# One of four drive products of a selective scan moved from VectorE to GpSimd

## The diff under test

For the last of every four states (k = 3) GpSimd makes the drive, into a buffer m_db in SBUF, from a copy m_bs of the spread B. TensorE spreads that B into psum_c, between C of state 0 and C of state 1, after the gather that follows C of state 0; ScalarE copies it out behind the decay of state 0; GpSimd makes the product behind its weighing of state 0. The decay of state 3 is written into psum_d, where the drive of state 1 was, together with its zeros at the image edges; the scan of state 3 takes its decays from psum_d and its drives from SBUF. The pitch of four states becomes the loop body on all four engines. Number and size of the matmuls stay as they are.

```diff
@@ -121,6 +121,7 @@
         m_da = part(0, 2, 2, N)
         m_h, m_hc = part(6 * N, 2, N), part(10 * N, 2, N)
         m_y = part(12 * N, 2, N)
+        m_bs, m_db = part(4 * N, N), part(5 * N, N)
         m_z_tanh = part(12 * N, 2, N)
 
         room2 = sb("room2", [P, 10 * N])
@@ -339,6 +340,7 @@
             pool.wait_ge(sem("m_log"), 2)
             pool.wait_ge(sem("m_da_edge"), 2)
             pool.sem_inc(sem("m_hc"), 4)
+            pool.sem_inc(sem("m_db"), 1)
             pool.tensor_tensor(m_dt[:, 1], m_log[:, 1], m_exp[:, 1], ALU.add).then_inc(sem("m_dt"), 1)
             pool.wait_ge(sem("m_dt"), 2)
             pool.tensor_tensor(m_dtx[:, 1], m_dt[:, 1], m_xs[:, 1], ALU.mult).then_inc(sem("m_dtx"), 1)
@@ -351,9 +353,16 @@
                 pool.wait_ge(sem("m_summed"), n + 1)
                 pool.tensor_tensor(m_hc[:, k % 2], m_h[:, k % 2], m_cs[k], ALU.mult).then_inc(sem("m_hc"), 1)
 
-            with pool.Fori(0, 2 * DS // 4) as i:
-                for k in range(4):
-                    weigh(i * 4 + k, k)
+            def drive_here(q, d):
+                pool.wait_ge(sem("m_bs"), q + 1)
+                pool.tensor_tensor(m_db, m_dtx[:, d], m_bs, ALU.mult).then_inc(sem("m_db"), 1)
+
+            for d in range(2):
+                with pool.Fori(d * DS // 4, (d + 1) * DS // 4) as i:
+                    for k in range(4):
+                        weigh(i * 4 + k, k)
+                        if k == 0:
+                            drive_here(i, d)
 
 
             for h in range(2):
@@ -499,21 +508,34 @@
             act.wait_ge(sem("m_dt"), 2)
             act.wait_ge(sem("m_a"), 1)
 
-            def decay(n, d, k):
+            def decay(q, n, d, k):
                 act.wait_ge(sem("m_c_psum"), n + 1)
                 act.wait_ge(sem("m_hc"), n + 1)
                 act.activation(m_cs[k], PC[:, :], ACT.Copy).then_inc(sem("m_cs"), 1)
                 act.wait_ge(sem("m_h"), n + 1)
                 lo, hi = (1, HW) if d == 0 else (0, HW - 1)
-                act.activation(m_da[:, d, k % 2].rearrange("p (b l) -> p b l", l=HW)[:, :, lo:hi],
+                decays = m_da[:, d, k % 2]
+                if k == 3:
+                    edge = HW - hi if d == 0 else HW - 1
+                    by_image = (lambda a: a.rearrange("p (b l) -> p b l", l=HW)[:, :, edge:edge + 1])
+                    act.activation(by_image(PD[:, :]), by_image(decays), ACT.Copy)
+                    decays = PD[:, :]
+                act.activation(decays.rearrange("p (b l) -> p b l", l=HW)[:, :, lo:hi],
                                m_dt[:, d].rearrange("p (b l) -> p b l", l=HW)[:, :, lo:hi],
                                ACT.Exp, scale=m_a[:].rearrange("p d s -> p (d s)")[:, bass.ds(n, 1)])\
                    .then_inc(sem("m_da"), 1)
 
+            def copy_drive(q):
+                act.wait_ge(sem("m_bs_psum"), q + 1)
+                act.wait_ge(sem("m_db"), q + 1)
+                act.activation(m_bs, PC[:, :], ACT.Copy).then_inc(sem("m_bs"), 1)
+
             for d in range(2):
                 with act.Fori(0, DS // 4) as i:
                     for k in range(4):
-                        decay(i * 4 + (d * DS + k), d, k)
+                        decay(i + d * DS // 4, i * 4 + (d * DS + k), d, k)
+                        if k == 0:
+                            copy_drive(i + d * DS // 4)
 
             def experts(m):
                 for h in range(2):
@@ -809,24 +831,30 @@
             dve.wait_ge(sem("m_dtx"), 1)
             dve.wait_ge(sem("m_dt"), 2)
 
-            def drive(n, d, slot):
-                dve.wait_ge(sem("m_b_psum"), n + 1)
-                dve.wait_ge(sem("m_h"), n + 1)
-                dve.tensor_tensor((PA, PD)[slot][:, :], m_dtx[:, d], (PA, PD)[slot][:, :], ALU.mult)\
-                   .then_inc(sem("m_drive"), 1)
-
-            def scan(n, d, slot):
+            def drive(q, k, d):
+                bank = (PA, PD)[k % 2][:, :]
+                dve.wait_ge(sem("m_b_psum"), q * 3 + (k + 1))
+                dve.wait_ge(sem("m_h"), q * 4 + (k + 1))
+                dve.tensor_tensor(bank, m_dtx[:, d], bank, ALU.mult).then_inc(sem("m_drive"), 1)
+
+            def scan(q, k, d):
                 order = slice(None) if d == 0 else slice(None, None, -1)
-                dve.wait_ge(sem("m_da"), n + 1)
-                dve.wait_ge(sem("m_drive"), n + 1)
-                dve.wait_ge(sem("m_hc"), n + 3)
-                dve.tensor_tensor_scan(m_h[:, slot, order], m_da[:, d, slot, order], (PA, PD)[slot][:, order], 0.0,
-                                       ALU.mult, ALU.add).then_inc(sem("m_h"), 1)
-
-            def states(n, d, slots=(0, 1)):
-                for slot in slots:
-                    drive(n + slot, d, slot)
-                    scan(n + slot, d, slot)
+                bank = (PA, PD)[k % 2][:, order]
+                dve.wait_ge(sem("m_da"), q * 4 + (k + 1))
+                if k == 3:
+                    dve.wait_ge(sem("m_db"), q + 2)
+                    decays, drives = bank, m_db[:, order]
+                else:
+                    dve.wait_ge(sem("m_drive"), q * 3 + (k + 1))
+                    decays, drives = m_da[:, d, k % 2, order], bank
+                dve.wait_ge(sem("m_hc"), q * 4 + (k + 3))
+                dve.tensor_tensor_scan(m_h[:, k % 2, order], decays, drives, 0.0, ALU.mult, ALU.add).then_inc(sem("m_h"), 1)
+
+            def states(q, d, ks=range(4)):
+                for k in ks:
+                    if k < 3:
+                        drive(q, k, d)
+                    scan(q, k, d)
 
             def output(d):
 
@@ -838,13 +866,14 @@
                     dve.wait_ge(sem("m_y_sum"), n)
                     dve.scalar_tensor_tensor(y, y, 0.5, m_z[:, d, columns(h)], ALU.mult, ALU.mult).then_inc(sem("m_y"), 1)
 
-            with dve.Fori(0, DS // 2) as i:
-                states(i * 2, 0)
+            with dve.Fori(0, DS // 4) as i:
+                states(i, 0)
             dve.wait_ge(sem("m_dtx"), 2)
-            states(DS, 1)
+            states(DS // 4, 1, range(2))
             output(0)
-            with dve.Fori(1, DS // 2) as i:
-                states(i * 2 + DS, 1)
+            states(DS // 4, 1, range(2, 4))
+            with dve.Fori(DS // 4 + 1, DS // 2) as i:
+                states(i, 1)
             output(1)
             dve.wait_ge(sem("m_res"), 1)
             for h in range(2):
@@ -1275,20 +1304,28 @@
             pe.sem_inc(sem("m_summed"), 2)
             pick = cst("pick")
 
-            def spread(n, s, d, slot, first=False):
-                pe.wait_ge(sem("m_h"), n + 1)
+            def across(dst, s, d):
                 for h in range(2):
-                    last = pe.matmul((PA, PD)[slot][:, h * 512:(h + 1) * 512], pick[:, bass.ds(s, 1)].to_broadcast([P, P]),
+                    last = pe.matmul(dst[:, h * 512:(h + 1) * 512], pick[:, bass.ds(s, 1)].to_broadcast([P, P]),
                                      m_bc[:, d, h * 512:(h + 1) * 512], start=True, stop=True)
-                last.then_inc(sem("m_b_psum"), 1)
+                return last
+
+            def spread(q, k, d, first=False):
+                n, s = q * 4 + k, (q - d * DS // 4) * 4 + k
+                if k < 3:
+                    pe.wait_ge(sem("m_h"), n + 1)
+                    across((PA, PD)[k % 2], s, d).then_inc(sem("m_b_psum"), 1)
                 if first:
                     pe.wait_ge(sem("m_z"), 2)
+                elif k == 1:
+                    pe.wait_ge(sem("m_bs"), q + 1)
                 else:
                     pe.wait_ge(sem("m_cs"), n)
-                for h in range(2):
-                    last = pe.matmul(PC[:, h * 512:(h + 1) * 512], pick[:, bass.ds(s + DS, 1)].to_broadcast([P, P]),
-                                     m_bc[:, d, h * 512:(h + 1) * 512], start=True, stop=True)
-                last.then_inc(sem("m_c_psum"), 1)
+                across(PC, s + DS, d).then_inc(sem("m_c_psum"), 1)
+
+            def spread_early(q, d):
+                pe.wait_ge(sem("m_cs"), q * 4 + 1)
+                across(PC, (q - d * DS // 4) * 4 + 3, d).then_inc(sem("m_bs_psum"), 1)
 
             def gather(n, slot, first, last_one):
                 pe.wait_ge(sem("m_hc"), n + 5)
@@ -1299,23 +1336,28 @@
                 return last
 
 
-            for n in range(3):
-                spread(n, n, 0, n % 2, n == 0)
+            for k in range(3):
+                spread(0, k, 0, k == 0)
+                if k == 0:
+                    spread_early(0, 0)
             for d in range(2):
-                n0 = d * DS
-                spread(n0 + 3, 3, d, 1)
+                n0, q0 = d * DS, d * DS // 4
+                spread(q0, 3, d)
                 if d == 1:
                     pe.wait_ge(sem("m_y_sum"), 2)
                 gather(n0, 0, True, False)
-                with pe.Fori(0, (DS - 4) // 2) as i:
-                    spread(i * 2 + (n0 + 4), i * 2 + 4, d, 0)
-                    gather(i * 2 + (n0 + 1), 1, False, False)
```

(12 more changed lines are left out.)

## The program it belongs to

```python
dt = softplus(dbc[..., :DT_RANK] @ dt_proj_w.T + dt_proj_b)
Bm = dbc[..., DT_RANK:DT_RANK + D_STATE]
Cm = dbc[..., DT_RANK + D_STATE:]
A = -jnp.exp(A_log)
dA = jnp.exp(dt[..., None] * A)                       # decay
dBu = dt[..., None] * Bm[:, :, None, :] * xs[..., None]   # drive
_, hs = jax.lax.associative_scan(combine, (dA, dBu), axis=1)   # h = dA * h + dBu
y = jnp.einsum('blds,bls->bld', hs, Cm) + xs * Dvec
```

## Baseline

| what | value |
|---|---|
| median time of three runs | 526.09 us |
| profiled execution, its time / its span | 527.04 us / 525.3 us |
| busy: PE, VectorE, GpSimd, ScalarE | 388.0, 342.2, 199.5, 167.5 us |
| scan stage (first scan to last), us from the span's start | 142.7 to 261.0 |
| VectorE busy from 160 to 180 us | 18.85 of 20 us |
| GpSimd, PE, ScalarE busy there | 13.77, 15.76, 11.65 us |
| granted clock 141-150, 150-160, 160-210, 210-220, 220-261 us | 0.50, 0.84, 1.00, 0.66, 1.00 |

### Its profile

How to read it: one execution, slowest core, us unless ns; L and a number is a source line. 1 busy time by engine, 2 the same in 40 slices (tenths; PEclk the granted TensorE clock), 3 DMA queues, 4 the chain that set the end, 5 groups by cost and what they waited for, 6 DMA issues and landing times.

```text
span 525.3 us, 4976 instructions
## 1 busy us (share of the span) xinstructions
PE 388.0 (74%) x1590; PEld 206.0 (39%) x1590; DVE 342.2 (65%) x702; ACT 167.5 (32%) x251; POOL 199.5 (38%) x166
## 2 busy tenths in 40 slices
PE   3989974479387876878767996468798393856994
PEld 1358851233032332323245442154555172344442
DVE  3174535356899999999854269565456788574356
ACT  2266422038655555356301001211443100501000
POOL 4085940315366666466626002531344402230000
PEclk9979995577569999799975998555569577555998
DMA  8400000000000000000000000000000000000000
GB/s 350 181 1 1 2 2 0 0 0 2 0 0 0 0 0 0 0 0 0 0 2 0 0 1 0 1 0 0 2 0 2 0 1 1 0 0 1 0 1 20
DMA packets 1460, 7.50 MB, mean 14 GB/s; under 512 B 288, under 2 KB 672, under 8 KB 928
## 3 DMA queue, kind: packets, MB, share of 16 engines
q1 hardware_dynamic: 1440, 7.24, 3.5%
HBM read 6.98 MB, written 0.26 MB: 14 GB/s over the span
## 4 chain that ended last, share of the span: by engine, by line
PE 26%; DVE 21%; issue 7%; POOL 4%; ACT 2%; DVEq 0%; POOLq 0%; PEldq 0%
PE psum_a L1392 3%; PE psum_b L1392 3%; POOL ln_r L249 2%; DVE room L1055 2%; PE psum_d L1424 2%; DVE ln_out L762 2%; DVE ln_stats L742 2%; PE psum_a L1339 2%; DVE ln_aff L932 1%; PE psum_c L1470 1%; DVE psum_a L815 1%; DVE psum_d L815 1%; PE psum_d L1359 1%; PE psum_d L1408 1%; PE psum_c L1408 1%
## 5 line engine op out<-in xcount | busy, mean ns | idle before, releaser
L352 POOL TENSOR_TENSOR room<-room 128x1024 f32<-128x1024 f32 x32 | 75.4, 2355 | 45.7 <-DVE room L823 40.2
L1296 PE MATMUL psum_b<-room,pack_g 128*128 128x512 f32 x128 | 63.3, 620 | 5.8 <-POOL room L352 3.1
L242 POOL TENSOR_SCALAR ln_ve<-ln_mv 128x4 f32<-128x4 f32 x24 | 6.2, 259 | 146.5 <-DVE ln_mv L745 146.4
L505 ACT ACTIVATE room<-psum_c 128x1024 f32<-128x1024 f32 x32 | 32.7, 1023 | 54.8 <-PE psum_c L1289 54.7
L1339 PE MATMUL psum_a<-pack_g,ln_out 128*64 128x128 f32 (+1 forms) x48 | 13.7, 428 | 38.6 <-DVE ln_out L762 38.6
L823 DVE TENSOR_TENSOR_SCAN room<-room,psum_a 128x1024 f32<-128x1024 f32 x16 | 36.6, 2287 | 4.0 <-DVE psum_a L815 2.7
L823 DVE TENSOR_TENSOR_SCAN room<-room,psum_d 128x1024 f32<-128x1024 f32 x16 | 36.6, 2287 | 3.0 <-DVE psum_d L815 2.9
L1296 PEld LDWEIGHTS psum_b<-room,pack_g 128*128 128x128 f32 x128 | 25.2, 199 | 29.4 <-issue 16.9
L508 ACT ACTIVATE room<-room,m_a 128x1020 f32<-128x1020 f32 x32 | 36.4, 1136 | 0.0
L281 POOL TENSOR_TENSOR room<-room 128x768 f32<-128x768 f32 x8 | 22.6, 2838 | 20.7 <-ACT room L420 14.2
L249 POOL TENSOR_TENSOR ln_r<-ln_ve,pack_g 128x4 f32<-128x4 f32 (+1 forms) x24 | 27.8, 1159 | 2.0
(11 more groups left out here) (326 smaller groups left out, 837.0 us busy)
## 6 DMA issues: line engine op xcount, KB each, us to landing
pack_gc<-in_gc SPq DMA_DIRECT2D x1, 1593.0 KB, 13.7
pack_gm<-in_gm SPq DMA_DIRECT2D x1, 1196.0 KB, 10.3
pack_gm<-in_gm SPq DMA_DIRECT2D x1, 1192.0 KB, 16.0
pack_g<-in_g SPq DMA_DIRECT2D x1, 1113.5 KB, 6.0
pack_g<-in_g SPq DMA_DIRECT2D x1, 851.0 KB, 8.0
pack_gx<-in_gx SPq DMA_DIRECT2D x1, 640.5 KB, 3.6
out<-room SPq DMA_DIRECT2D x2, 128.0 KB, 2.4
pack_low<-in_low SPq DMA_DIRECT2D x1, 224.0 KB, 7.9
```

The costliest lines, as they stand in the source:

```text
L352: pool.tensor_tensor(m_hc[:, k % 2], m_h[:, k % 2], m_cs[k], ALU.mult).then_inc(sem("m_hc"), 1)
L505: act.activation(m_cs[k], PC[:, :], ACT.Copy).then_inc(sem("m_cs"), 1)
L1296: last = pe.matmul(PB[:, h * 512:(h + 1) * 512], ident, m_hc[:, slot, h * 512:(h + 1) * 512], start=first, stop=last_one, skip_group_check ...
```

## Measured

Change in run time: -0.43%.

The kernel takes 523.15 us, median of 8 runs (522.22 to 524.23), against 525.29 us for the kernel before on the same chip: a ratio of 0.9957, interval 0.9942 to 0.9972. It is about 2 us faster, where 7 were forecast. The time lies just inside the predicted range of 515.5 to 523.5, which is due to the range's width and not to the forecast waits. The profiled execution's own time is 523.12 us, its span 521.0.

The account below looks back on a forecast made before the run. VectorE was taken to set the scan stage's pace: 10.5 us off for eight drives, cut to 8.0 by a 0.3 us wait per four states, less about 1 us elsewhere, gave 519 us, range 515.5 to 523.5.

Parts of the forecast that it names:

- The floor: Scan stage, VectorE setting the pace: four states take 14.40 - 1.31 = 13.09 us without one drive, 10.5 us off in all.
- GpSimd's load: Scan stage, GpSimd: five products per four states, 5 x 2.36 = 11.8 us, fit under 13.1 with little left over.
- The loop through psum_c: Scan stage, PE and ScalarE: five spread-copy turns per four states make VectorE wait 0.3 us for the decay of state 1.
- strongest way to the other side: Scan stage: psum_c turns and gathers don't overlap as drawn, or granted clock falls; four states 14.8 us, kernel 529; slower 0.06.
- about 1 us set aside for the output step and the start of the stage: Output step, VectorE products slowed beside GpSimd, and stage start at granted clock 0.50: about 1 us taken off the gain.
- The direction, faster: Whole kernel: faster than the kernel before, chance 0.90.

## Afterwards

### Why the prediction was wrong

**The floor was near.** The prediction had VectorE set the pace and priced the eight drives taken from it at 10.5 us. By the scans' starts in the changed kernel a drive is worth 3.60 - 2.20 = 1.40 us, 11.2 in all. With GpSimd's product and the early spread and copy of its B left out the kernel took 517.08 us, 8.8 below the kernel before, and the scan stage shrank by 9.2 us (118.25 to 109.02); about 2 us of waits were left even then.

**The step that failed is GpSimd's load, put at no wait at all: VectorE's wait for GpSimd at state 3 came to 3.8 us and is the main cause of the shortfall.** The prediction said that five products of 2.36 us, 11.8 in all, fit under the 13.1 us of four states, and took that for enough. The sum fits; the order doesn't leave room. GpSimd's product stands between the weighing of state 0 and that of state 1, and the scan of state 3 writes over the state which the weighing of state 1 reads.

From the end of the scan of state 0 GpSimd needs three operations, 3 x 2.36 = 7.1 us, while VectorE reaches the scan of state 3 after 2 x 3.60 = 7.2 us. The slack is 0.1 us, and a weighing whose buffer is free already starts some 0.2 us behind its scan. And the weighing of state 0 can't start at the end of its scan: its output buffer, one of two, must first be emptied by the gather of state 2 of the four before, on PE. In the second, fourth, sixth and eighth four (four states in a row, counted from the first) it started 1.23, 2.40, 2.55 and 0.92 us behind the end of its scan. Take off what the scan of state 1 had itself waited in the meantime (0.27, 1.43, 1.59 and 0 us) and the 0.1 of slack: 0.86, 0.87, 0.86 and 0.82, against waits of 0.86, 0.87, 0.87 and 0.83 at the scan of state 3. With 0.22 and 0.14 us in the third and seventh four the wait comes to 3.8 us over the stage.

One more buffer for the weighed states, with all the work left in, took this wait to 0.04 us, the stage from 115.8 to 112.0 us and the kernel to 517.59 us, a ratio to the kernel before of 0.9838 where the change alone has 0.9957. Leaving out GpSimd's product took it to 0 as well (517.9 us), though from the second four on the weighing of state 0 still started 0.9 to 1.2 us behind its scan. So the wait needs both, the product in the chain and the late start; a GpSimd that is simply too full is ruled out by the run with the buffer, which does the same five products.

Two things made the gather, and so the weighing, late. One is the early spread of B for GpSimd: the gather stands behind C of state 1 on PE, and that C waits until the early B is copied out of psum_c. With the product left out, at a granted clock of 1.00 (170 to 180 us), the weighing of the third four started 1.20 us behind its scan; with the early spread and copy left out too it was 0.22. The prediction followed this turn through psum_c as far as the decay and left out the gather behind it. The other is a gather at the lower clock: with the early spread and copy alone left out, gathers of 3.01 to 3.62 us in place of 1.88 made the weighing late in the same four fours, and the wait at state 3 stayed at 3.79.

In sums: forecast were 10.5 us off VectorE, less 2.4 at state 1 and about 1 for the rest. The stage shows 11.2, less 3.98 at state 1, 0.88 at state 0 and 3.79 at state 3: it is 2.5 us shorter.

By the two ratios the third buffer is worth about 6 us of the whole kernel. The spans of the two profiled executions differ by 4.7: 3.8 in the stage, 1.4 behind it, and 0.5 the other way ahead of it. What differs outside the stage was not settled. Over the profiles of the kernel before, the changed one and the four that were run beside them, the part behind the last scan went from 261.5 to 264.3 us, so small differences of whole times say little of the stage: without the product the stage is 2.7 us shorter than with the buffer, and the kernels take 517.9 and 517.59 us.

The Trainium skill, "Perfetto Trace Analysis", section "Identifying the Most-Contended Engine", takes occupancy as the measure for VectorE, ScalarE and GpSimd. In this stage (141 to 260 us) it is 104 of 119 us for VectorE and 94 for GpSimd, and by it VectorE is the one to relieve. The trace agrees as far as the stage got 2.5 us shorter when VectorE lost eight drives; that VectorE then waited for GpSimd, at 94 of 119 us, was read from the releasers. The same page of the Trainium skill, section "Optimization Strategy", says that a gap that keeps coming back on the engine that should be saturated can mean too few buffers. The trace agrees: 0.83 to 0.87 us came back in every second four, and a buffer removed it.

**The loop through psum_c was right in kind and at the full clock in size.** The prediction gave the scan of state 1 a wait of 0.3 us in every four for its decay, because B for GpSimd takes a turn through psum_c ahead of C of state 1. With the third buffer, in the second to fourth four, at the full clock, the wait was 0.24 to 0.25 us and four states took 13.13 to 13.23 us where 13.4 were forecast. Over the stage of the changed kernel it was 3.98 us where 8 x 0.3 = 2.4 were expected, and 3.0 of it stand in two fours, in or just behind stretches where the granted clock was 0.57 (180 to 184 and 214 to 218 us). Ahead of the first of them PE had been idle for 2.30 us, waiting for the scan of state 2. The prediction had named a fall of the granted clock in the stage as its strongest way to the other side, with 14.8 us for every four; the two fours took 15.21 and 15.59 us, of which 0.87 each is the wait at state 3. With the early spread and its copy left out the wait at state 1 fell to 1.65 us, but the kernel gained little (522.63 us), because the wait at state 3 stayed.

**Of the about 1 us set aside for the output step and the start of the stage, some half came.** At the start, where the granted clock was 0.50, the scan of state 1 waited 0.69 us, 0.4 above the 0.3 of every four; that wait is gone with the early spread left out. From the second scan of the backward direction to the third, across the output, it was 8.25 us in place of 8.12: one two-operand product of VectorE, which had run for 2.44 us beside GpSimd, took 1.30, and its twin 2.06 in place of 0.69. The Trainium skill, "GPSIMD Engine Reference", section "8. Key points", has the two engines contend where VectorE reads two operands from SBUF; the trace agrees, 1.30 and 2.06 us for work that takes 0.69 alone.

The direction, faster, came out as forecast, and by the drives taken off VectorE; the size missed by the 3.8 us at state 3, and by some 1.6 us more than forecast at state 1, where the waits stood out at the lower clock.

### What to carry to other kernels

Moving work to an engine with room needs more than its sum of busy time under the new pitch: follow the operation that now stands behind the moved one, from what releases it to who waits for it, and count the slack in that chain. Here it was 0.1 us, so nearly every late start was paid in full. Look up also what frees the output buffer of the operation ahead: GpSimd's waits for that buffer were 5.5 us in all in the kernel before, and VectorE waited for none of them; after the move they were 16.6. One buffer more can be worth more than the move itself, here about 6 us against 2. The product put at another place in GpSimd's order was not run.

### What the runs showed of the hardware

The scan runs at the same pace with its decays in PSUM and its drives in SBUF (2284 ns mean) as the other way round (2286). ScalarE's decay into PSUM took 1107 ns against 1138 into SBUF, and its copy of four zeros per partition ahead of it 174 ns. In the changed kernel the weighing that ran beside VectorE's output step took 2.80 us in place of 2.36, and VectorE's two products there 1.30 and 2.06; in the kernel before the weighing took 2.35, and the product beside it 2.44. The granted clock in the stage is not set by the list of matmuls alone: the stretch from 180 to 184 us ran at 0.57 in the changed kernel and at 1.00 with the product left out or the third buffer added, with the same matmuls in the stage. In the changed kernel the fall came with an idle time of PE of 2.30 us (to 179.79); one of 2.31 us (to 242.00) was followed by 1.00 from 241 to 245 us. What decides between the two is not shown.
